# Decay spans of a four-way scan from constant masks, four units at a time; the second visit to a token added on chip

**Trace summary.** The page is one execution under the profiler, slowest core; times in us unless marked ns, Lnnn a source line. Parts: engine busy times, 40 slices in busy tenths (PEclk is TensorE's granted clock), DMA queues, the critical chain, the costliest instruction groups (busy, mean ns, idle before and its releaser), DMA issues. The chain is left out here.

```text
span 1151.7 us, 32487 instructions; the slowest of 8 cores (1132.8 to 1151.7 us)
## 1 busy us (share of the span) xinstructions
PE 947.4 (82%) x13046; PEld 834.8 (72%) x13046; DVE 722.6 (63%) x1345; ACT 516.0 (45%) x1251; POOL 613.1 (53%) x530
## 2 busy tenths in 40 slices
PE   2399995989968978998628999988999999980777
PEld 1377774979968845877627998877899888880555
DVE  2523220012137629789957899776899989983995
ACT  2144442534433226778733444433454444441554
POOL 2400000000014046745319997986999999993893
PEclk9999997989888978999777899887999999995899
DMA  8266787788511001353676356676654444418993
GB/s 189 84 180 191 183 199 195 199 216 212 141 44 47 1 32 52 117 179 110 179 215 167 105 140 181 154 223 170 173 140 135 128 129 131 125 49 184 241 261 94
DMA packets 139942, 169.72 MB, mean 147 GB/s; under 512 B 52465, under 2 KB 123409, under 8 KB 137858
## 3 DMA queue, kind: packets, MB, share of 16 engines
q1 hardware_dynamic: 138934, 155.15, 51.1%
q10 hardware_dynamic: 860, 12.51, 4.1%
HBM read 106.89 MB, written 67.95 MB: 152 GB/s over the span
## 5 line engine op out<-in xcount | busy, mean ns | idle before, releaser
L1538 ACT ACTIVATE sc_e<-sc_ps_diff 128x672 f32<-128x672 f32 x112 | 81.9, 731 | 233.3 <-PE sc_ps_diff L1453 233.3
L1490 PEld LDWEIGHTS sc_ps_yd<-sc_xdt,sc_m 64*56 64x56 f32 x5376 | 164.5, 132 | 16.0 <-issue 9.9
L1490 PE MATMUL sc_ps_yd<-sc_xdt,sc_m 64*56 64x32 f32 x5376 | 162.2, 215 | 9.4 <-issue 9.2
L1404 POOL TENSOR_TENSOR sc_w_high<-sc_u,sc_masks 128x672 fp32r<-128x672 f32 x112 | 147.7, 1319 | 14.2 <-PE sc_ps_diff L1453 11.7
L1404 POOL TENSOR_TENSOR sc_w_low<-sc_u,sc_masks 128x672 fp32r<-128x672 f32 x112 | 147.7, 1319 | 0.0
L108 POOL TENSOR_TENSOR mo_gl<-space,mo_gh 96x1344 fp32r<-96x1344 f32 x1 | 4.4, 4412 | 229.8 <-ACT mo_gh L705 229.8
L663 DVE TENSOR_TENSOR space<-tp_ps_tp,space 96x448 f32<-96x448 f32 x42 | 23.3, 613 | 136.9 <-PE tp_ps_tp L618 136.4
L1592 DVE TENSOR_TENSOR sc_m<-sc_e,sc_ps_misc 128x672 f32<-128x672 f32 x112 | 95.1, 849 | 20.8 <-ACT sc_e L1538 20.7
L1453 PE MATMUL sc_ps_diff<-sc_w_high,sc_later_r 128*128 128x336 f32 x224 | 85.8, 387 | 18.9 <-POOL sc_w_low L1404 18.8
L653 ACT COPY tp_o<-tp_ps_op 56x896 f32<-56x896 f32 x36 | 59.4, 1651 | 88.8 <-PE tp_ps_op L608 88.8
L1414 POOL TENSOR_TENSOR sc_kept<-sc_state,sc_ecum 128x384 f32<-128x384 f32 x112 | 94.9, 848 | 2.7 <-DVE sc_state L1607 2.5
(11 more groups left out here) (225 smaller groups left out, 2604.4 us busy)
## 6 DMA issues: line engine op xcount, KB each, us to landing
so_y<-y SPq DMA_DIRECT2D x56, 336.0 KB, 13.2
sc_u<-u SPq DMA_DIRECT2D x56, 224.0 KB
sc_u<-u SPq DMA_DIRECT2D x112, 112.0 KB
y<-sc_y SPq DMA_DIRECT2D x56, 168.0 KB
y<-sc_y SPq DMA_DIRECT2D x112, 84.0 KB
u<-space SPq DMA_DIRECT2D x16, 448.0 KB, 5.8
toeplitz<-tables SPq DMA_DIRECT2D x56, 126.0 KB
gated_w<-pr_xo SPq DMA_DIRECT2D x56, 126.0 KB
```

The lines of the kernel that those rows point to most:

```text
L1404: ins = pool.tensor_tensor(part[P][:], per_head(record(n, r), SIDE), seen.unsqueeze(1).to_broadcast([128, HEADS, SIDE]), ALU.mult)
L1490: ins = pe.matmul(yd_ps[half * HALF:half * HALF + SIDE, cols], m_[P][rows, h], xdt[P][rows, cols], start=True, stop=True)
L1538: act.activation(e[P][:].rearrange("p (t h) q -> p t (h q)", t=2), diff_ps[:, :, 0:HH * SIDE], ACT.Exp).then_inc(e_ready[P], 1)
```

**Timings so far.**

| What | Before |
|---|---|
| Time, median of 3 executions | 1151.61 us (1151.53 to 1160.9) |
| Profiled execution: time, and span of its slowest core | 1153.48 us, 1151.7 us |
| Busy over the span: PE, DVE, POOL, ACT | 947.4, 722.6, 613.1, 516.0 us |
| Window 650 to 700 us (scan): PE, DVE, POOL busy; granted clock | 50.00, 48.64, 49.90 us; 1.00 |
| Window 700 to 800 us (scan): PE, DVE, POOL busy; granted clock | 88.21, 76.81, 82.64 us; 0.84 |
| Window 900 to 1000 us (scan): PE, DVE, POOL busy; granted clock | 92.36, 90.92, 100.00 us; 1.00 |
| Window 1040 to 1150 us (last stage): PE, DVE, POOL busy; clock; DMA share; GB/s | 65.00, 76.90, 69.85 us; 0.81; 0.85; 200 |
| Weighings `sc_m<-sc_e` begun in 660 to 680, 700 to 720, 780 to 800 us | 6, 6, 3 |
| First exponential of a scan unit | in 580 to 600 us |
| POOL `sc_w_high`, `sc_w_low` (128x672), one each in every unit | 1,311 ns each |
| POOL multiply of two full 112x384 operands (`oi_skip`) | 1,005 ns |
| Loads `so_y<-y` of the last stage | 56 of 336.0 KB |

**Computes.**

```python
def _ssd_chunk_scan(x, dt, A, Bs, Cs, R):
    dA = jnp.transpose(dtc, (0, 1, 3, 2)) * A[None, None, :, None]
    Acum = jnp.cumsum(dA, axis=-1)
    diff = Acum[..., :, None] - Acum[..., None, :]
    Lmat = jnp.where(tri, jnp.exp(diff), 0.0)
    xdt = xc * dtc[..., None]
    Y_diag = jnp.einsum('bcqhn,bcshn,bchqs,bcshp->bcqhp', Cc, Bc, Lmat, xdt)
    decay_last = jnp.exp(Acum[..., -1:] - Acum)
    states = jnp.einsum('bcqhn,bchq,bcqhp->bchpn', Bc, decay_last, xdt)
    chunk_decay = jnp.exp(Acum[..., -1])
    # S <- chunk_decay * S + states, carried from chunk to chunk
    Y_off = jnp.einsum('bcqhn,bchpn,bchq->bcqhp', Cc, prev, jnp.exp(Acum))
    return (Y_diag + Y_off).reshape(Bsz, L, Hh, P)
...
xs = jnp.stack([x0, x1, x0[:, ::-1], x1[:, ::-1]], axis=2)
ys = _ssd_chunk_scan(xs_h, dt, A, Bs, Cs, R) + xs_h * Dmat
y = ys[:, :, 0] + ys[:, ::-1, 2] + unT(ys[:, :, 1]) + unT(ys[:, ::-1, 3])
y = (y - mu) / jnp.sqrt(var + 1e-05) * out_norm_g + out_norm_b
y = y * z
return jnp.einsum('bhwd,cd->bhwc', y, out_proj_w)
```

**Modification.**

- The spans and the sums come from constant bf16 masks, one 128x128 mask for every token q and one for each of four sums, made on the host and loaded once in an earlier stage. The rates, cut in three bf16 pieces (`rates`), are the moving operand, for a group of four units at once: 4 units x 12 heads = 48 columns. One matmul for each mask and piece: 12 for the sums and 168 for the spans of a group, in eight slices of seven tokens. The two 128x672 products of `steps`, and the masking of the scores, are gone; the triangle is in the masks.
- The products by the step and by the decay to the end (`step_in`, `to_end`) move from VectorE to GpSimd.
- Rows and columns have one result array each. A token's first visit by a pair goes to the `first` array; at its second visit GpSimd adds the loaded first result to `toff`, or at the middle batch one copied within on-chip memory. The skip term is added by GpSimd in the first half of the row units. `scan_out` loads two arrays and GpSimd adds them.
- TensorE begins each unit with `from_state` and `to_state`; scores, spans, sums and the turn come between these and `within`. The scan loads four batches deep, not three.

```diff
             def decays(m):
-                ln, ser, raw = (mine(b, m) for b in (sp_["ln"], sp_["ser"], sp_["raw"]))
+                ln, ser = (mine(b, m) for b in (sp_["ln"], sp_["ser"]))
                 field = lambda r: records(m)[:, :, :, r * HEADS:(r + 1) * HEADS]
-                dve.tensor_tensor(raw, ln, ser, ALU.add).then_inc(raw_ready, 1)
-                dve.wait_ge(raw_ready, m * 3 + 1)
                 if m >= PAIRS - IN_IMAGE:
 
                     dve.wait_ge(a_taps, NB * N_A)
@@ -1170,14 +1161,13 @@
 
                     after(dve, rec_out, m * WAYS * 16)
                 split = lambda x: x.rearrange("p w (k h) -> p w k h", k=NDIR)
-                dve.tensor_copy(field(DT), split(raw)).then_inc(raw_ready, 1)
-                dve.wait_ge(raw_ready, m * 3 + 2)
-                dve.tensor_tensor(raw, raw, aneg[:].unsqueeze(1).to_broadcast(list(raw.shape)), ALU.mult).then_inc(raw_ready, 1)
-                dve.wait_ge(raw_ready, m * 3 + 3)
-                high_bits(dve, field(DA_HIGH), split(raw)).then_inc(rec_done, 1)
-                dve.tensor_tensor(field(DA_REST), split(raw), upper_half(split(raw)), ALU.subtract).then_inc(rec_done, 1)
-                dve.wait_ge(rec_done, m * 4 + 2)
-                low_part(dve, field(DA_LOW), split(raw), field(DA_HIGH)).then_inc(rec_done, 1)
+                dve.tensor_tensor(field(DT), split(ln), split(ser), ALU.add).then_inc(dt_ready, 1)
+                dve.wait_ge(dt_ready, m + 1)
+                rates = aneg[:].rearrange("p (k h) -> p k h", k=NDIR).unsqueeze(1).to_broadcast([TOK, len(pair_blocks(m)) * GB, NDIR, HEADS])
+                dve.tensor_tensor(field(DA), field(DT), rates, ALU.mult).then_inc(rec_done, 1)
+                dve.wait_ge(rec_done, m * 3 + 1)
+                dve.tensor_tensor(field(DA_REST), field(DA), upper_half(field(DA)), ALU.subtract).then_inc(rec_done, 1)
+                dve.wait_ge(rec_done, m * 3 + 2)
                 dve.tensor_tensor(field(DA_REST2), field(DA_REST), upper_half(field(DA_REST)), ALU.subtract).then_inc(rec_done, 1)
...
+class SpanMasks:
+
+
+    def __init__(self, S):
+        self.packed = S.sb("span_masks", [128, (SUMS + SIDE) * 128 // 2])
+        self.loaded = S.sem("span_masks_in")
+        self.masks = self.packed[:].bitcast(BF16)
+
+    def load(self, eng, a):
+        eng.dma_start(self.packed[:], a["span_masks"][:]).then_inc(self.loaded, 16)
+
+    def sums(self, kind):
+        return self.masks[:, kind * 128:(kind + 1) * 128]
+
+    def spans(self, q):
+        return self.sums(SUMS + q)
+
...
+        HALF = HALF_ROWS
         NBATCH = SIDE // 2
-        NBUF = 3
+        NBUF = 4
...
+        rates = S.sb2("rates", [128, PIECES, GROUP, HEADS], dtype=BF16)
+        e = S.sb2("e", [128, GROUP, HEADS, SIDE])
+        m_ = S.sb2("m", [128, HEADS, SIDE])
         AHEAD = 4
         bct = S.sb2("bct", [128, 2, 128], AHEAD)
-        UPTO, ALL, LATER = 0, 1, 3
-        ecum = S.sb2("ecum", [128, 3, HEADS], AHEAD)
...
+        y, first = ([S.sb2(f"{n}{P}", [128, 2, DI]) for P in range(PAIRS)] for n in ("y", "first"))
+        ds, skip = S.sb("ds", [128, NDIR, DI]), S.sb("skip", [128, DI])
+        MIDDLE = NBATCH // 2 - 1
+        SECOND = SIDE // 2
...
             def store(P, batch):
                 s, c = batch % 2, 2 * batch
+                dram = y_drams[P] if batch > MIDDLE else first_drams[P]
                 done(sp, y_ready, (c + 1) * PAIRS + P)
-                sp.dma_start(two_chunks(y_drams[P], P, c), y[P][s][there]).then_inc(stored[P][s], 16)
+                sp.dma_start(two_chunks(dram, P, c), y[P][s][there]).then_inc(stored[P][s], 16)
                 for j in range(2):
-                    sp.dma_start(chunk(y_drams[P + 2], P, c + j, 1), y[P][s][back, j]).then_inc(stored[P][s], 16)
-
-            for batch in range(NBUF - 1):
+                    sp.dma_start(chunk(dram, P, c + j, 1), y[P][s][back, j]).then_inc(stored[P][s], 16)
+
+            def carry(P, j):
+
+                mine, theirs = y[P][MIDDLE % 2], first[P][(MIDDLE + 1) % 2]
+                done(sp, y_ready, (2 * MIDDLE + j) * PAIRS + P)
+                sp.dma_start(theirs[back, 1 - j], mine[there, j]).then_inc(carried[P], 16)
+                sp.dma_start(theirs[there, 1 - j], mine[back, j]).then_inc(carried[P], 16)
+
+            def load_first(P, batch):
+
+                s, c, twin = batch % 2, 2 * batch, NBATCH - 1 - batch
+                sp.wait_ge(stored[P][twin % 2], (stores_ahead(twin) + 1) * 3 * 16)
+                sp.wait_ge(first_blank, PAIRS * 2)
+                if batch > MIDDLE + 2:
+                    sp.wait_ge(added[P], additions((c - 3) * PAIRS + P))
+                sp.dma_start(first[P][s][there], two_chunks(first_drams[P], P, c)).then_inc(first_in[P][s], 16)
+                for j in range(2):
+                    sp.dma_start(first[P][s][back, j], chunk(first_drams[P], P, c + j, 1)).then_inc(first_in[P][s], 16)
...
-            def steps(n):
+            def step_in(n):
 
                 P, c = unit(n)
                 wait_loaded(pool, n)
-                done(pool, diff_ready, n - PAIRS)
-                for part, r in ((w_high, DA_HIGH), (w_low, DA_LOW)):
-                    ins = pool.tensor_tensor(part[P][:], per_head(record(n, r), SIDE), seen.unsqueeze(1).to_broadcast([128, HEADS, SIDE]), ALU.mult)
-                ins.then_inc(w_ready[P], 1)
+                done(pool, yd_ready, n - PAIRS)
+                at = DI + P * RW + DT * HEADS
+                steps = buffer(u, n)[:, at:at + HEADS].unsqueeze(2).to_broadcast([128, HEADS, HP])
+                pool.tensor_tensor(heads(xdt[P][:]), heads(buffer(u, n)[:, 0:DI]), steps, ALU.mult).then_inc(xdt_ready[P], 1)
+
+            def to_end(n):
+
+                P, c = unit(n)
+                pool.wait_ge(ecum_ready, n // GROUP + 1)
+                done(pool, xdt_ready, n)
+                done(pool, st_ready, n - PAIRS)
+                to_the_end = decay(n, LATER).unsqueeze(1).unsqueeze(3).to_broadcast([128, 2, HEADS, HP2])
+                pool.tensor_tensor(xdd[P][:].rearrange("p t (h c) -> p t h c", h=HEADS), halves(xdt[P]), to_the_end, ALU.mult).then_inc(xdd_ready[P], 1)
 
             def keep(n):
 
                 P, c = unit(n)
+                pool.wait_ge(ecum_ready, n // GROUP + 1)
                 done(pool, s_ready, n - PAIRS)
-                done(pool, ecum_ready, n)
-                both = lambda t: t[:].rearrange("p d (h c) -> p (d h) c", h=HEADS)
-                whole = ecum[n % AHEAD][:, ALL:ALL + 2].rearrange("p d h -> p (d h)").unsqueeze(2).to_broadcast([128, 2 * HEADS, HP2])
-                pool.tensor_tensor(both(kept[P]), both(state[P]), whole, ALU.mult).then_inc(kept_ready[P], 1)
...
+            def add_skip(n):
+
+                P, c = unit(n)
+                wait_loaded(pool, n)
+                after(pool, added[P], additions(n) - 1)
+                pool.tensor_tensor(skip[:], buffer(u, n)[:, 0:DI], ds[:, 0], ALU.mult).then_inc(skipped, 1)
+                done(pool, toff_ready, n)
+                pool.wait_ge(skipped, c + 1)
+                pool.tensor_tensor(toff[P][:], toff[P][:], skip[:], ALU.add).then_inc(added[P], 1)
+
+            def add_first(n):
+
+                P, c = unit(n)
+                batch = c // 2
+                if batch == MIDDLE + 1:
+                    pool.wait_ge(carried[P], 4 * 16)
+                else:
+                    s = batch % 2
+                    pool.wait_ge(first_in[P][s], len(range(MIDDLE + 2 + (MIDDLE + s) % 2, batch + 1, 2)) * 3 * 16)
+                done(pool, toff_ready, n)
+                pool.tensor_tensor(toff[P][:], toff[P][:], first[P][batch % 2][:, c % 2], ALU.add).then_inc(added[P], 1)
+
+            step_in(0)
+            to_end(0)
+            pool.wait_ge(ds_in, 16)
+            for k in range(1, NDIR):
+                after(pool, d_sum, k - 1)
+                pool.tensor_tensor(ds[:, 0], ds[:, 0], ds[:, k], ALU.add).then_inc(d_sum, 1)
+            pool.wait_ge(d_sum, NDIR - 1)
             for n in range(UNITS):
+                P, c = unit(n)
                 keep(n)
-                if n + 2 < UNITS:
-                    steps(n + 2)
-                if n == SUM_AT:
-                    ahead.sum_weights(pool)
-                if n in range(SKIP_AT, SKIP_AT + NB * GB * SKIP_EVERY, SKIP_EVERY):
-                    ahead.skip_group(pool, (n - SKIP_AT) // SKIP_EVERY)
+                if n + 1 < UNITS:
+                    step_in(n + 1)
+                    to_end(n + 1)
+                if c >= SECOND:
+                    add_first(n)
+                elif P == 0:
+                    add_skip(n)
...
-                for at, mask in ((UPTO, upto_b), (ALL, forward_b), (ALL + 1, backward_b), (LATER, later_b)):
-                    for r in (DA_HIGH, DA_REST, DA_REST2):
-                        ins = pe.matmul(misc_ps[P][:, CUM + at * HEADS:CUM + (at + 1) * HEADS], mask[:], upper_half(record(n, r)), start=(r == DA_HIGH), stop=(r == DA_REST2))
```

(184 more changed lines are left out.)

208 lines of the change are left out of this document (93 added, 115 removed).

**Effect.** Change in run time: +0.42%.

The changed kernel takes 1157.12 us (median of 12 executions, 1153.33 to 1164.33), the kernel before 1153.04 us (12 executions). The ratio is 1.0042, with a 95% interval of 1.0023 to 1.0062: 0.4% slower. Ratios compare only executions in which neither die of four cores ran long at a lower clock, as one does now and then with any kernel. The profiled execution took 1157.22 us, and the span of its slowest core was 1155.4 us.

What follows compares the result with a forecast made beforehand. The prediction took the last stage as load-bound and the scan as neither gaining nor losing, with TensorE's increase set against vanishing stalls. 1151.6 - 33 (last stage) - 8 (ahead of the scan) gave about 1110 us; predicted 1108 us, range 1075 to 1145 us.

Steps and rivals of the forecast that it cites:

- The last stage loses half its loads: Last stage: load-bound at some 113 us; halving its loads leaves an estimated 80 us, a gain of about 33 us.
- The 80 us forecast for it: Last stage after the change: PE busy 65 us at a clock of 0.81, estimated as 80 us with the ramp.
- the 113 us: Last stage before the change: some 113 us, bound by loads, VectorE and GpSimd both waiting for the result arrays.
- Some 8 us less ahead of the scan: Ahead of the scan: shorter record building and blanking were to save some 8 us.
- The bf16 matmuls with 48 columns: Scan, TensorE: 45 per unit at 31 to 40 ns, 1.4 to 1.8 us; net 0.3 to 0.7 us more per unit.
- The 31 ns: Scan: time for each of the twelve old sums matmuls, 0.37 us together, taken as the new matmuls' lower cost.
- 40 ns: Scan: estimated cost of each wider, 48-column matmul, giving 1.8 us per unit.
- the stalls: Scan: skip-load waits go, a fourth buffer and early state products help; 3.7 to 4.1 us per unit, no net change.
- 3.9 us per unit: Scan before the change: taken as running from about 600 to 1038 us, 3.9 us for each of 112 units.
- waits for skip loads: Scan: the wait for the skip loads was counted among the stalls that the change removes; no separate size given.
- GpSimd stays at about 3.4 us: Scan: GpSimd swaps two 1.31 us products for two of 0.84 us, plus about 1.0 us adding, per unit.
- The strongest way to the other side: Scan: matmuls of 45 ns or more, lower clock, 4.5 us per unit, 65 us added; slower by over 1%: 0.07.

**Why the prediction was wrong.**

The prediction was 1108 us, and the kernel took 1157.12 us, 0.4% more than before. The main cause of the measured outcome is TensorE's instruction stream in the scan. For each unit of the scan TensorE now executes 230 instructions in place of 174. This lengthens the gap-free part of a unit from 3.34 to 3.54 us, 22 us over 112 units, and brings a stop wherever a block of 256 instructions is done before the DMA engines have delivered the next: 42.3 us in place of 9.2 us. With the scan's input loads left out and the same instructions, these stops fell to 20.8 us and the scan to 426 us. With a third of the new span matmuls left out, and nothing else, the scan fell from 450 to 410 us and the kernel took 0.967 of the time of the kernel before.

- *The last stage loses half its loads, and 33 us.* Right: 109.7 to 81.9 us, a gain of 27.8 us. The 80 us forecast for it were met; the 113 us it was set against were those of one core, where the mean of eight is 109.7 us.
- *Some 8 us less ahead of the scan, from shorter record building and blanking.* Wrong. The stages ahead take 598.4 us in both kernels: what VectorE saves in the records was not on the path. And the first unit came 6.3 us later, since its weighing waits for the spans of four units, 168 matmuls that TensorE did in 6.5 us, mostly at half clock; these are 4.9 of the 6.3 us.
- *The bf16 matmuls with 48 columns cost 31 to 40 ns each, so that TensorE's unit grows by 0.3 to 0.7 us.* The mechanism was right and the size too high: 25.5 ns each at full clock, and 0.20 us more per unit. The 31 ns read off the twelve matmuls of 12 columns took in 0.07 us ahead of the larger matmul behind them; among themselves they too stood 25 ns apart. So at full clock the 36 more columns cost nothing, and the count of instructions does; 40 ns was their pace at half clock.
- *Against this stand the stalls, which go, so that the scan neither gains nor loses at 3.7 to 4.1 us per unit.* This is the step that failed: it had no term for the delivery of TensorE's instructions, and in place of no change the 112 units took 27.9 us more. The unit takes 4.02 us, within the span, but the baseline was wrong: 3.9 us per unit counted the 12 us start with the scan, and the 112 units of before took 3.77 us each. The old stalls did go (15.7 us of them, and 11.5 us of what the half clock cost), but the change added 33 us of stops for instructions. The stops in the kernel before that I read as waits for skip loads were largely of this kind already. From 700 to 830 us on core 7 one of 4.6 us was a wait for GpSimd, which stood at a skip load, and four, 10.2 us, were at a block's end. In the longest, 782.55 to 786.40 us, TensorE stood still within the weighted products; the packet of instructions landed at 784.82 us.
- *GpSimd stays at about 3.4 us and is not the bound.* Right for the changed kernel: with its additions left out the scan was 6 us shorter, or 9 us on the four cores that were at half clock no longer than in the changed kernel. It is the next bound: with two thirds of the span matmuls left out, VectorE waited some 100 us for GpSimd's additions and the scan stayed at 404 us.
- *The strongest way to the other side: matmuls of 45 ns or more and a lower clock, 1180 us.* It came out on that side, but by neither. The matmuls were faster and the clock was granted higher: the mean over the span (median core of each die) is 0.933 and 0.935, where it was 0.918 and 0.916.

The sum of the misses: 28 us in the scan, 14 us ahead of it and 5 us in the last stage are the 47 us between a forecast gain of 43 us and a measured loss of 4 us.

That TensorE begins each unit with the state's products was worth nothing measurable: with the old order put back the ratio to the kernel before is 1.0056 (1.0028 to 1.0085), and with the new one 1.0042 (1.0023 to 1.0062). TensorE was the pace in either order.

**What to carry to other kernels.**

Where an engine paces a stage and its instructions are short, count its instructions as well as their time: here it took about 4 us until the next block of 256 could be entered, and longer where its packet began late. TensorE at 15.4 ns per instruction (3.54 us for 230) outran its own program, while at 19.2 ns (3.34 us for 174) it hardly did. One bf16 piece less in the spans, at the price of precision, took 40 us off this scan; GpSimd's additions left out took off some 9 us. Whether fewer, wider matmuls with the same result would do as much was not tried. Half the loads of a load-bound stage paid 28 us here, until its matmuls became the limit; see what else in the same change lands on the engine that has no slack.

**What the runs showed of the hardware.**

- A pair of weight load (128x128) and matmul in bf16 took 25.5 ns at full clock with 48 columns, as with 12 (25 ns from start to start in the kernel before). At half clock it took 40 ns with 48 columns and 26 to 27 ns with 12.
- The instruction packets of TensorE (16 KB) come later when more data is moved. With the loads of the scan gone, 84 in place of 147 GB/s, stops at block ends fell from 42.3 to 20.8 us. From a packet's landing to the first instruction of its block, 1.2 to 1.7 us passed on blocks with a stop.
- A wait on a semaphore already reached, as an instruction of its own among short matmuls, cost some 40 ns: 24 of them made the weighted products of a unit 0.92 us longer. In that kernel TensorE had no long stops, and yet 175 of the scan's 582 us were at half clock; why was not tried.
- In the kernel before the clock was at half from 785.5 to 802.5 us on core 7. It fell while TensorE stood still (782.55 to 786.40 us), and a unit took 5.86 us there in place of 3.39 us.
